# The exponents of the decays: prepared rows fetched by DMA, or narrow selecting matmuls

## What was changed

`decays` no longer takes the query's sums from rows that a DMA has brought. One matmul of 512 columns per half writes the negative key sums and the mask (stationary: `cum`, moving: `minus`, repeated by a step of zero), and four matmuls of 128 columns each, one per head, add the query's sums (stationary: one column of `sel` repeated 128 times, moving: `cum`). All that fed the rows is gone: the stores of `cum` to DRAM, the fetches, the reload of the shared tile at the start of each image and of `local_diag` at its end. `pairs` (shared) is replaced by separate tiles `minus`, `local_diag`, `factors` and `gmx`.

```diff
-                def decays(k, j, g, q, r):
+                def decays(k, j, g, q):
 
                     i = k % NBR
-                    pe.wait_ge(rows_in[j], r + 16)
                     pe.wait_ge(ebuf_ready, HEAD + q)
                     part = cum[:, bass.ds((g + k // NBR) * UT + j * Q, Q)]
                     for half in range(2):
-                        ins = mm(pd[:, half * 512:(half + 1) * 512], part, pairs[i][:, half * 512:(half + 1) * 512],
-                                 start=True, stop=True, skip_group_check=True)
+                        r = i * NH + half * 4
+                        mm(pd[:, half * 512:(half + 1) * 512], part,
+                           minus[:, r:r + 4, :].unsqueeze(3).broadcast_to([P, 4, 32, 4]),
+                           start=True, stop=False, skip_group_check=True)
+                        for h in range(4):
+                            ins = mm(pd[:, half * 512 + h * Q:half * 512 + (h + 1) * Q],
+                                     sel[:, r + h:r + h + 1].broadcast_to([96, P]), part[0:96, :],
+                                     start=False, stop=(h == 3), skip_group_check=True)
                     ins.then_inc(decay_mm, 1)
...
-            for i in range(NBR):
-                heads = slice(i * NH, (i + 1) * NH)
-                af(pairs[i][0:96, :].rearrange("c (h t) -> c h t", h=NH),
-                   selbase[:, heads].unsqueeze(2).broadcast_to([96, NH, Q]), ACT.Copy, scale=-1.0)
-                for h in range(NH):
-                    ins = af(pairs[i][96:P, h * Q:(h + 1) * Q].rearrange("c (q t) -> c q t", t=4),
-                             after[96:P, 96:P].unsqueeze(2).broadcast_to([32, 32, 4]), ACT.Copy, scale=NEVER)
-            ins.then_inc(selectors_made, 1)
+            af(minus[0:96, :, :], selbase[:].unsqueeze(2).broadcast_to([96, 32, 32]), ACT.Copy, scale=-1.0)
+            af(minus[96:P, :, :], after[96:P, 96:P].unsqueeze(1).broadcast_to([32, 32, 32]), ACT.Copy,
+               scale=NEVER).then_inc(selectors_made, 1)
...
-                sp.dma_start(shared[:], pairs_dram).then_inc(rows_prepared, 16)
-                for cut in range(CUTS):
-                    cols = slice(cut * CT, (cut + 1) * CT + (UT if cut == CUTS - 1 else 0))
-                    sp.wait_ge(cum_ready, b * CUTS + cut + 1)
-                    sp.dma_start(cum_dram[:, :, cols].rearrange("a n t -> (a n) t"), cum[0:96, cols]).then_inc(rows_prepared, 16)
-                sp.wait_ge(rows_prepared, (b + 1) * (16 * (CUTS + 1)))
...
-                def fetch_rows(j, g, i):
-
-                    at = g * UT + j * Q
-                    cols = slice(at, at + Q) if isinstance(g, int) else bass.ds(at, Q)
-                    sp.dma_start(pairs[i][96:99, :].rearrange("a (h t) -> a h t", h=NH),
-                                 cum_dram[:, i * NH:(i + 1) * NH, cols]).then_inc(rows_in[j], 16)
```

More of the change, by code:

```diff
@@ L79, in hybrid_kernel @@
         skip = sb("skip", [P, NBR, 2])
+        minus = sb("minus", [P, 32, 32], BF16)
         small = sb("small", [P, 256])
@@ L88, in hybrid_kernel @@
         local_w = sb("local_w", [P, 9])
-        shared = sb("shared", [P, NBR * NH * Q // 2])
-        pairs = [shared[:, i * (NH * Q // 2):(i + 1) * (NH * Q // 2)].bitcast(BF16) for i in range(NBR)]
-        local_diag = shared[:, 0:9 * P].rearrange("c (r n) -> c r n", r=9)
+        local_diag = sb("local_diag", [P, 9, P])
         at = {}
@@ L150, in hybrid_kernel @@
         sew = sb("sew", [P, 5])
-        gmx = shared[:, 9 * P + TT // 2:9 * P + TT // 2 + 4 * (L // P)].rearrange("c (a s) -> c a s", a=4)
+        gmx = sb("gmx", [P, 4, L // P])
         eps = sb("eps", [P, 1])
@@ L161, in hybrid_kernel @@
         powers, remainder = (mix[0][0:96, i * 4:(i + 1) * 4, :].rearrange("c e n -> c (e n)") for i in range(2))
[L162 to L166, removed]
+        factors = sb("factors", [96, TT], BF16)
         power_dram = nc.dram_tensor("power_dram", [NBR, L], F32).ap()
@@ L229, in hybrid_kernel @@
         proj_in, experts_in = sem("proj_in"), sem("experts_in")
[L230 to L233, removed]
         skip_made = sem("skip_made")
@@ L293, in _ @@
             sp.dma_start(brf[4], a["x"][0]).then_inc(image_in, 16)
[L295 to L299, removed]
-            def image(b, following):
-                sp.dma_start(shared[:], pairs_dram).then_inc(rows_prepared, 16)
-                for cut in range(CUTS):
-                    cols = slice(cut * CT, (cut + 1) * CT + (UT if cut == CUTS - 1 else 0))
-                    sp.wait_ge(cum_ready, b * CUTS + cut + 1)
-                    sp.dma_start(cum_dram[:, :, cols].rearrange("a n t -> (a n) t"), cum[0:96, cols]).then_inc(rows_prepared, 16)
-                sp.wait_ge(rows_prepared, (b + 1) * (16 * (CUTS + 1)))
-                def fetch_rows(j, g, i):
-                    at = g * UT + j * Q
-                    cols = slice(at, at + Q) if isinstance(g, int) else bass.ds(at, Q)
-                    sp.dma_start(pairs[i][96:99, :].rearrange("a (h t) -> a h t", h=NH),
-                                 cum_dram[:, i * NH:(i + 1) * NH, cols]).then_inc(rows_in[j], 16)
[L316 to L331, removed]
-                    for i in range(NBR):
[L333 to L349, removed]
@@ new lines, in image @@
+            def image(b, following):
+                with sp.Fori(0, NG) as g:
+                    for i in range(NBR):
+                        n = sp.snap(b * (NG * NBR) + g * NBR + i)
+                        sp.wait_ge(power_copied, HEAD + n + 1)
+                        stored = (power_dram[i, bass.ds(g * UT, UT)].rearrange("(q t) -> q t", q=4) if i % 2 == 0 else
+                                  power_dram[i].rearrange("(r s) -> s r", s=HW)[bass.ds(g * ROWS, ROWS), :])
+                        sp.dma_start(stored, power[i % 2][0:P:32, :],
+                                     allow_slow_non_contiguous=(i % 2 == 1)).then_inc(power_stored[i % 2], 16)
@@ L606, in spread_decays @@
                     ins.then_inc(decay_rows_mm, 1)
-                decays(0, 0, 0, b * AHEAD, b * ((NG * NBR + 1) * 16))
+                decays(0, 0, 0, b * AHEAD)
                 spread_decays(0, 0)
@@ L636, in body @@
                     us, a_ = pe.snap(b * ((NG + 1) * NBR) + gg * BU), pe.snap(b * AHEAD + gg * 2 * BU)
-                    r0, r1 = pe.snap(b * ((NG * NBR + 1) * 16) + gg * (BU * 16)), pe.snap(b * (NG * NBR * 16) + gg * (BU * 16))
                     v_, xl = pe.snap(b * SILUS + gg * BU), pe.snap(b * (CONVS + 1) + gg * BU)
@@ L688, in body @@
                         p, i = k // NBR, k % NBR
-                        decays(k, 1, g2, a_ + 2 * k + 1, r1 + k * 16)
+                        decays(k, 1, g2, a_ + 2 * k + 1)
                         turn_and_pair(k, 1, v_, a_ + 2 * k + 1, n + 1)
@@ L695, in body @@
                         project_x_ahead(k)
-                        decays(k + 1, 0, g2, a_ + 2 * k + 2, r0 + (k + 1) * 16)
+                        decays(k + 1, 0, g2, a_ + 2 * k + 2)
                         turn_and_pair(k + 1, 0, v_, a_ + 2 * k + 2, n + 1)
@@ L722, in _ @@
                 pe.wait_ge(ebuf_ready, HEAD + (b + 1) * AHEAD)
-                pe.wait_ge(local_in, (b + 1) * 16)
                 for q in range(LOCAL_PE):
@@ L736, in spread_factors @@
                             pe.wait_ge(branch_normed, HEAD + b * (NBR * NT) + r - 3)
-                        mm(factor_bank(r), sel[:, i * NT + t:i * NT + t + 1].broadcast_to([96, P]), factors,
+                        mm(factor_bank(r), sel[:, i * NT + t:i * NT + t + 1].broadcast_to([96, P]), factors[:],
                            start=True, stop=True).then_inc(factors_mm, 1)
@@ L869, in _ @@
                 af(cum[96:P, j * Q:(j + 1) * Q].rearrange("r (s q) -> r s q", q=4),
-                   ident[96:P, 96:P].unsqueeze(2).broadcast_to([32, 32, 4]), ACT.Copy).then_inc(keys_made, 1)
-            for i in range(NBR):
-                heads = slice(i * NH, (i + 1) * NH)
-                af(pairs[i][0:96, :].rearrange("c (h t) -> c h t", h=NH),
-                   selbase[:, heads].unsqueeze(2).broadcast_to([96, NH, Q]), ACT.Copy, scale=-1.0)
-                for h in range(NH):
-                    ins = af(pairs[i][96:P, h * Q:(h + 1) * Q].rearrange("c (q t) -> c q t", t=4),
-                             after[96:P, 96:P].unsqueeze(2).broadcast_to([32, 32, 4]), ACT.Copy, scale=NEVER)
-            ins.then_inc(selectors_made, 1)
+                   ident[96:P, 96:P].unsqueeze(2).broadcast_to([32, 32, 4]), ACT.Copy)
+            af(minus[0:96, :, :], selbase[:].unsqueeze(2).broadcast_to([96, 32, 32]), ACT.Copy, scale=-1.0)
+            af(minus[96:P, :, :], after[96:P, 96:P].unsqueeze(1).broadcast_to([32, 32, 32]), ACT.Copy,
+               scale=NEVER).then_inc(selectors_made, 1)
             af(par("A"), par("A"), ACT.Exp).then_inc(a_step, 1)
@@ L1131, in _ @@
             dve.wait_ge(pos_mm, 1)
-            dve.wait_ge(keys_made, (L + UT) // Q)
-            v.memset(cum[96:99, :], 1.0)
```

(6 more changed lines are left out.)

## The computation

```python
dt = jax.nn.softplus(dt + dtb)
dA = jnp.exp(dt * -jnp.exp(Alog))

def step(h, inp):
    dA_t, dt_t, x_t, B_t, C_t = inp
    h = dA_t[:, :, None, None] * h + (dt_t[:, :, None] * x_t)[..., None] * B_t[:, None, None, :]
    y = jnp.einsum('bhdn,bn->bhd', h, C_t)
    return (h, y)
```

## Where the time went without the edit

| | before |
|---|---|
| median of 3 runs | 9310.81 us |
| the profiled execution, its own time | 9306.26 us |
| its span in the trace | 9304.4 us |
| TensorE matmuls busy | 7641.9 us (82%) |
| VectorE busy | 8049.0 us (87%) |
| ScalarE busy | 5104.6 us (55%) |
| chain that ended last, by engine | DVE 49%, issue 27%, PE 17%, ScalarE 2% |
| in the loop, 1700 to 2000 us: VectorE, TensorE, ScalarE busy | 292.36, 262.48, 204.52 us of 300 |
| granted clock there | 1.00 |
| start of the `spread_decays` matmuls in two units on end | 1700.34 and 1711.82 us |

### Profiler output for the unedited kernel

How to read it: one execution, slowest core, us unless ns; L and a number is a source line. 1 busy time by engine, 2 the same in 40 slices (tenths; PEclk the granted TensorE clock), 3 DMA queues, 4 the chain that set the end, 5 groups by cost and what they waited for, 6 DMA issues and landing times.

```text
span 9304.4 us, 203706 instructions
## 1 busy us (share of the span) xinstructions
PE 7641.9 (82%) x58428; PEld 4734.3 (51%) x58428; DVE 8049.0 (87%) x14655; ACT 5104.6 (55%) x12218; POOL 1489.2 (16%) x2378
## 2 busy tenths in 40 slices
PE   5888778887788877888778887788877888778887
PEld 3655345553455534655345553455534655355553
DVE  6999679996799967999679996799967999679996
ACT  5666246652566525665256652566525665256652
POOL 1111111111111121111211112111121110211102
PEclk9999899998899989999899998899988999899998
DMA  1000000000000000000000000000000000000000
GB/s 36 2 2 9 22 15 2 2 9 23 14 2 2 9 24 14 2 2 9 24 14 2 2 9 25 13 2 2 10 25 12 2 2 12 23 12 2 2 13 23
DMA packets 153927, 101.29 MB, mean 11 GB/s; under 512 B 102529, under 2 KB 137097, under 8 KB 150793
## 3 DMA queue, kind: packets, MB, share of 16 engines
q1 hardware_dynamic: 153096, 93.07, 3.4%
HBM read 67.40 MB, written 25.62 MB: 10 GB/s over the span
## 4 chain that ended last, share of the span: by engine, by line
DVE 49%; issue 27%; PE 17%; DVEq 4%; ACT 2%; POOL 0%; ACTq 0%; SPq 0%; DMA 0%; POOLq 0%
DVE arena L1204 12%; DVE mix L1276 5%; DVE wide L1245 4%; DVE arena L1215 4%; DVE xd L1263 3%; DVE wide L1243 3%; DVE zg L1299 3%; PE px L745 3%; DVE state L1282 2%; PE pd L830 2%; DVE gm L1260 2%; DVE arena L1339 2%; PE px L503 1%; DVE mix L1516 1%; DVE mix L1166 1%
## 5 line engine op out<-in xcount | busy, mean ns | idle before, releaser
L1204 DVE SCALAR_TENSOR_TENSOR arena<-pre,conv_w,arena 128x256 f32<-128x256 f32 x4752 | 2160.9, 509 | 37.2 <-ACT arena L917 32.9
L439 POOL TENSOR_TENSOR arena<-state,dec 128x128 f32<-128x128 f32 x1024 | 508.8, 505 | 5762.1 <-DVE state L1282 5285.7
L982 ACT ACTIVATE ebuf<-pd 128x1024 f32<-128x1024 f32 x1032 | 1054.6, 1022 | 496.0 <-DVE mix L1276 496.0
L1276 DVE SCALAR_TENSOR_TENSOR mix<-ebuf,gm 128x1024 f32<-128x1024 f32 x1024 | 1247.6, 1218 | 0.0
L536 PE MATMUL px<-ust,w_in 128*128 128x256 f32 x3216 | 886.6, 387 | 0.0
L662 PE MATMUL pyy<-mix,xd 128*32 128x128 f32 x16384 | 660.7, 279 | 227.4 <-DVE mix L1276 227.3
L581 PE MATMUL pd<-shared,cum 128*128 128x512 bf16 x2064 | 621.0, 383 | 155.1 <-DMA shared<-cum_dram 155.1
L1263 DVE TENSOR_TENSOR xd<-pt,wd 128x512 f32<-128x512 f32 x1024 | 697.3, 681 | 0.0
L536 PEld LDWEIGHTS px<-ust,w_in 128*128 128x128 f32 x3216 | 620.8, 194 | 87.4 <-issue 0.4
L662 PEld LDWEIGHTS pyy<-mix,xd 128*32 128x32 f32 x16384 | 385.7, 109 | 520.4 <-DVE mix L1276 361.9
L977 ACT ACTIVATE btok<-pt 128x64 f32<-128x64 f32 x1032 | 219.5, 213 | 738.1 <-PE pt L593 738.0
(11 more groups left out here) (255 smaller groups left out, 15464.9 us busy)
## 6 DMA issues: line engine op xcount, KB each, us to landing
arena<-in_x SPq DMA_DIRECT2D x9, 2048.0 KB, 9.1
shared<-cum_dram SPq DMA_DIRECT2D x1032, 6.0 KB
zg<-in_x SPq DMA_DIRECT2D x64, 256.0 KB, 2.9
out<-br SPq DMA_DIRECT2D x128, 128.0 KB, 1.7
shared<-pairs_dram SPq DMA_DIRECT2D x8, 1024.0 KB, 5.2
power_dram<-power SPq DMA_DIRECT2D x512, 1.0 KB
cum_dram<-cum SPq DMA_DIRECT2D x24, 192.0 KB, 2.1
shared<-local_dram SPq DMA_DIRECT2D x8, 576.0 KB, 3.4
```

Source lines behind the costliest of these rows:

```text
L982: af(ebuf[:].rearrange("c h t -> c (h t)"), pd[:], ACT.Exp).then_inc(ebuf_ready, 1)
L1204: ins = v.scalar_tensor_tensor(o, pre[k % 2][:, t, r:r + UT], conv_w[:, i, t, r:r + 1], o, ALU.mult, ALU.add)
L1276: v.scalar_tensor_tensor(mix[j][:], ebuf[:], 1.0, gm[j][:].unsqueeze(1).broadcast_to([P, NH, P]), ALU.min, ALU.mult).then_inc(mix_ready, 1)
```

## On the chip

Slower: a run takes 3.5% more time than it did.

The kernel after takes 9636.52 us (median of 4 runs, 9628.66 to 9647.47) against 9315.02 us for the kernel before in the same comparison: ratio 1.0347, 95% interval 1.033 to 1.0365. The spans of the two traces are 9626.9 and 9304.4 us, a difference of 322.5 us.

The account below looks back on a forecast made before the run. The prediction took a per-unit cycle of TensorE and ScalarE, with both decay calls on it, to bound the kernel. It summed 9311 + 471 - 35 = 9747 us and predicted 9745 us, range 9580 to 9960 us.

Parts of the forecast that it names:

- The term per unit: In the loop over 512 units: both decay calls lengthen each unit by 1.16 - 0.24 = 0.92 us, 471 us in all.
- The chain: In each unit: TensorE's decay calls and ScalarE's work release each other in one cycle, with a single 0.24 us wait on VectorE.
- The rival: In the loop: VectorE alone sets the period, added matmuls fit TensorE's 1.1 us idle time; 9275 us, chance of faster 0.06.
- The size of a call: In each decay call: eight added 128-column matmuls cost 0.58 us, estimated between 0.43 and 0.86 us; 1.16 us per unit.
- The slack: In each unit: TensorE's single wait on VectorE, 0.24 us, absorbs that much of the added matmul time.
- The gain: At each image's start: without row fetches, at most 32 us over eight images, plus some 5 us of shorter preparation; 35 us taken.

## Review

### Why the prediction was right, and where it was not

The prediction said 9745 us, slower, and named the place of the added matmuls as the cause. Direction and place were right. That the measured 9636.5 us came near the number is in part luck: the sum has two errors that offset each other. The term per unit was too large (471 us, where the ordinary units gave 203 us), and a term of 174 us was missing. With the growth per unit at its true size and nothing else mended, the same sum would have given some 9500 us, below the stated range.

- **The main cause**, shown by runs: eight narrow matmuls in each of the two decay calls of a unit, on a chain of TensorE and ScalarE that closes once per unit. With these matmuls alone added to the kernel before, in that place, it took 9678.6 us against 9302.0 us; with as many added where TensorE idles, 9359.5 us, and the ordinary unit was not longer (11.53 us, against 11.64 before and 12.08 after the change). The chain was read rightly: decay call, transposes, token copy, exponent, copy of x, square, output projection, and back. The loss of 322 us is 203 us of longer ordinary units and 174 us at the branch, less 54 us of gain. The rival, that the added work fits into the idle time of 1.1 us, fails because the work stands ahead of the exponent and the idle time behind it; the 0.87 us wait for the square is still in the trace of after.
- **The size of a call** was put at 0.58 us more, between 0.43 us for the columns and 0.86 us with each weight load in full. It measured 0.44 us: 55 ns per narrow matmul, the lower bound. No weight load shows. This term was sized too large.
- **The slack**, 0.24 us per unit, was read from one unit. In units like it the sum is right with the measured call: 2 x 0.44 - 0.24 = 0.64 us, and 11.48 us became 12.10. But before, only three of the seven ordinary units of a body took 11.5 us; the others took 11.7 to 11.9, and all take 12.10 now. Over the whole run the outputs had waited 227.3 us for VectorE's product, 0.44 us per unit, and they wait 6.1 us after the change. On average 0.445 us came, not 0.92, so 203 us over 456 ordinary intervals. This step failed in size: the call was put too dear and the slack too small.
- **The step that was missing** is the loop's branch. The prediction priced a unit and multiplied by 512. But 48 intervals hold the branch, and these grew from 13.66 to 17.28 us, 174 us in sum. TensorE's program of a body of 8 units grew by 8 x 32 = 256 instructions (16 matmuls and 16 weight loads per unit). The packets on one instruction queue went from 174 to 622: before, none came in the six passes of an image's loop, after it 9 in each. TensorE passed the branch without a pause before and pauses for 2.4 us on average after, and in 43 of the 48 intervals (2 before) the granted clock fell to half. By the five intervals without such a drop, an estimate, the clock is 128 of the 174 us. With as many matmuls where TensorE idles there were 622 packets and pauses of 2.55 us too; with the narrow matmuls taken out of the changed kernel there were 173 packets and no pause of TensorE at the branch. With 16 units per body and a third of the branches the changed kernel took 9526.0 us, and the half clock in its loops fell from 283 to 119 us. The Trainium skill ("Runtime: NRT & Kernel Launch", section "Instruction fetch mechanics") says that TensorE's instruction memory holds 2048 instructions and is filled in blocks of 16 KiB, and that a taken branch whose target is not in the current window of two pages makes the engine wait until the target page is fetched. The traces agree in the size of the packets, 16 KB each (10.19 MB in 622), and the changed kernel agrees in the pause. The kernel before does not agree with a window of two pages: it went back over a body of some 1750 recorded matmuls and weight loads with no packet and no pause, and the measurement decides. The body of the changed kernel, with some 1990, is fetched anew; where between the two the limit lies, no run here shows.
- **The gain** was put at some 35 us: 4 us at the start of each of 8 images and some 5 us of preparation. With the row traffic removed and the narrow matmuls left out, so that the exponents lack the query's sums, the kernel took 9260.3 us against 9302.0 us, 42 us less; the start, the stretches between the loops and the tail of the changed kernel are together 54 us shorter. The row fetches held up nothing inside the loop, as said: its ordinary intervals were 11.64 us without them, as with them. The first decay call starts 0.13 us after the last sums, instead of 4 us.

### What to carry to other kernels

Idle time of an engine is room only for work that may stand where the idle time is; follow the chain from the added work to the next wait, and count each place where the work stands on it. A loop body has a length as well as a duration: when a change adds instructions to it, price the passage of the branch apart from the ordinary turn, and look at the packets of the instruction queues. What a pause at the branch costs also hangs on the slack behind it: 92 us more in the branch intervals made the loops only 41 us longer where the ordinary units had slack, and 174 us stayed in full where they had none. Here one could have the 42 us of the removed row traffic without the loss only if the query's sums came to the exponents without more work ahead of the exponent; that was not tried.

### What the runs showed of the hardware

- A bf16 matmul of 128 columns with its own weights, in rows of four, cost 55 ns at full clock, and in rows of sixteen 56 ns. The weights were one column read 128 times. The moving operand of the wide matmul was read with a step of zero, and one matmul took 382 ns on average with it (narrow matmuls taken out) and 383 ns without it (before). The Trainium skill ("TensorE: Matmul & The Clock Gate", section "Back-to-back issue gap") gives about 81 ns per matmul of 128 columns for a sustained stream with weight loads; this trace has 55 ns, and the measurement decides.
- With the body that TensorE fetches anew in each pass (9 packets of 16 KB), it paused for 2.1 to 2.8 us at the branch, with no engine named as releaser, and the granted clock then fell to 0.5 in 43 of 48 cases, for 6.8 us in 38 of them. In the kernel before, which fetched nothing in these passes and whose longest TensorE pause in such an interval was 0.9 to 1.0 us, it fell in 2 of 48. A drop of 6.8 us made the branch interval 3.1 us longer (17.71 against 14.62 us). No run had the pause without the added matmuls, so what each of the two does to the clock is not told apart, except that with a third of the branches the half clock went from 283 to 119 us under the same work.
